# A graph-attention layer: edge bytes turned in 32x32 word blocks on VectorE, both masks from one ScalarE square

### Which function is being tuned?

```python
h = relu(layernorm(x))
Wh = h @ W.T
s1, s2 = Wh @ a1, Wh @ a2
e = leaky_relu(s1[:, None] + s2[None, :], 0.2)
e = where(adj == 0, -1e9, e)
out = x + softmax(e, axis=1) @ Wh
```

### Which lines change?

- The adjacency is loaded in units of 32 rows by 8192 columns; each quarter of the columns lies on 32 partitions (four transfers of 256 KB a unit in place of one of 1 MB for 128 partitions). x is loaded in the same order of nodes.
- VectorE computes the edges of a unit in one instruction of 128x2048 as fp8e4 bytes, with s2 read from PSUM, and turns the bytes as f32 words in blocks of 32x32 (128x512 words) into SBUF. TensorE's transposes of edges go.
- ScalarE reads the turned bytes as fp8e5 and squares them with a scale and a bias into int16; the two bytes of each int16, read as fp8e5, are the positive and the negative mask. VectorE's mask passes go. The masks are constants other than 1, which the row factors divide out. The products now have fp8e5 masks against f16 weights.
- Steps are of one row tile and 2048 columns; there are still 256, of 32 matmuls each. There are four mask buffers where there were two.
- The first stage is new: VectorE's batch statistics in place of sums and squares, normalisation on GpSimd, s1 and s2 spread by matmuls with patterns. No edges are computed before it ends. The first two row tiles are worked interleaved, and the low halves of the weights are shared between VectorE (positive) and GpSimd (negative).

```diff
-                sp.dma_start(adj_sb[k % NADJ][:], adj_v[g, :, :, k * ACOLS:(k + 1) * ACOLS])\
-                  .then_inc(adj_in[k % NADJ], 16)
+                for q in (0, 2, 1, 3):
+                    sp.dma_start(adj_sb[j % UPG][q * UR:(q + 1) * UR, :], adj_v[p * UPP + j, q])\
+                      .then_inc(adj_in[j % UPG], 16)
...
-                    last = nc.vector.scalar_tensor_tensor(
-                        out=edge[s % NE][:, i * ACOLS:(i + 1) * ACOLS], in0=s2row[:, s * ACOLS:(s + 1) * ACOLS],
-                        scalar=s1_now[:, i:i + 1], in1=adj_sb[s % NADJ][:, i, :].bitcast(U32),
-                        op0=ALU.add, op1=ALU.mult, saturate=False)
+                nc.vector.scalar_tensor_tensor(out=edge[slot][:], in0=s2_all, scalar=s1_now[gl][:, slot:slot + 1],
+                                               in1=adj_sb[slot][:].bitcast(U32), op0=ALU.add, op1=ALU.mult,
+                                               saturate=False).then_inc(edge_ready, 1)
...
-                        last = nc.tensor.transpose(turned16[s % NE][:, o:o + P],
-                                                   pairs[s % NE][:, (i * ST // 2 + t) * P:(i * ST // 2 + t + 1) * P],
-                                                   ident16[:])
+                nc.vector.transpose(turned[gl][:].rearrange("p (b u r) -> p u b r", u=UPG, r=UR)[:, slot],
+                                    edge[slot][:].bitcast(F32).rearrange("p (b w) -> p b w", w=UR))\
+                    .then_inc(unit_turned, 1)
...
-                nc.scalar.activation(sign[s % NB].rearrange("q (b k i) -> q b k i", k=2, i=P),
-                                     turned8[s % NE].rearrange("q (b i k) -> q b k i", k=2, i=P), ACT.Sign)\
-                    .then_inc(step_out, 1)
...
-                last = nc.vector.tensor_scalar(posm[s % NB], sign[s % NB], 0.0, None, ALU.max)
-                    last = nc.vector.tensor_scalar(negm[s % NB], sign[s % NB], -1.0, 0.0, ALU.mult, ALU.max)
+                nc.scalar.activation(masks[i % NB].rearrange("p (b k i) -> p b k i", k=4, i=P),
+                                     turned[gl][:].bitcast(E5)[:, s * ST * P:(s + 1) * ST * P]
+                                     .rearrange("p (b i k) -> p b k i", i=P, k=4), ACT.Square,
+                                     scale=MASK_SCALE, bias=mask_bias[:]).then_inc(step_masked, 1)
...
-                            last = nc.tensor.matmul(acc[:, 2 * i + m, 0:2 * F1], mask[b][:, o:o + P],
-                                                    w16[:, s * ST + t, m, :, :],
+                mask_of = masks[i % NB].bitcast(E5).rearrange("p (t i m) -> p t m i", i=P, m=2)
+                        last = nc.tensor.matmul(acc[:, 2 * gl + m, 0:2 * F1], mask_of[:, t, 1 - m], w16[:, s * ST + t, m, :, :],
+                                                start=(s == 0 and t == 0), stop=(s == SPG - 1 and t == ST - 1))
...
+            def pair(r, p):
+                for j in range(UPP):
+                    wait_edges(r, p, j)
+                    if j < 2:
+                        turn(r, p - 1, UPP - 2 + j)
+                    else:
+                        turn(r, p, j - 2)
+                    edges(r, p, j)
...
+                        if j == 3:
+                            sums_out(r, p - 2, 1)
+                        if j == 5:
+                            factors(r, p - 2)
+                    if j == 7:
+                        sums_out(r, p - 1, 0)
```

More of the change, by code:

```diff
@@ L54 @@
 TINY = 1e-20
+GRID = 1536.0
+UNIT = 2.0 ** 23
+HALF = 2.0 ** -14 * UNIT
+EDGE = 2.0 ** 15
+MASK_BIAS = (1280.0 ** 0.5 - 173.0 ** 0.5) / 2
+MASK_SCALE = (1280.0 ** 0.5 + 173.0 ** 0.5) / 2 / EDGE
+POS_ONE = 1.25 * 2.0 ** -14
+NEG_ONE = -1.25 * 2.0 ** -4
 XT = 8
-NADJ = 4
-ACOLS = 1024
 GT = 2
[L60 to L64, removed]
+UR = 32
+UPG = P // UR
+UPP = GT * UPG
+NQ = 4
+ST = 16
+NB = 4
 def build_gat(nc, x, adj, W, a, out):
@@ L70, in build_gat @@
     NX = NT // XT
-    NG = NT // GT
+    NP = NT // GT
     NS = NT // ST
-    CG = N // ACOLS
+    QC = N // NQ
+    NBLK = QC // P
     F1 = F + 1
[L75 to L86, removed]
+    FX = F + 3
+    C1, C2 = F + 1, F + 2
+    SPG = NS
+    BATCHES = [(0, 1), (1, 3), (3, 5), (5, 7), (7, 8)]
+    FIRST = [(0, 0), (0, 1), (0, 2), (1, 0), (1, 1), (1, 2), (0, 3), (1, 3)]
+    adj_v = adj.rearrange("(u r) (q c) -> u q r c", r=UR, q=NQ)
+    x_v = x.rearrange("(q b w k) f -> q w b (k f)", q=NQ, b=NBLK, k=4)
+    x_g = x.rearrange("(g t p) f -> g p t f", t=GT, p=P)
+    out_v = out.rearrange("(g t p) f -> g p t f", t=GT, p=P)
     with ExitStack() as ctx:
@@ L93, in sem, with early_tile @@
             return ctx.enter_context(nc.semaphore(name))
[L96 to L123, removed]
+        adj_sb = [sb(f"adj_sb{i}", [P, QC], I32) for i in range(UPG)]
+        edge = [sb(f"edge{i}", [P, QC], E4) for i in range(4)]
+        turned = [sb(f"turned{i}", [P, NBLK * P], F32) for i in range(GT)]
+        masks_all = sb("masks", [P, NB, ST * P], I16)
+        masks = [masks_all[:, i, :] for i in range(NB)]
+        wh = sb("wh", [P, NT, FX], F32)
+        s1rep = sb("s1rep", [P, NT * UPG + UPG], F32)
+        w16_all = sb("w16", [P, NT * 2 * 2 * F1], F16)
+        w16 = w16_all[:].rearrange("p (t m k f) -> p t m k f", m=2, k=2, f=F1)
+        early = w16_all[:].bitcast(F32)
+        x_sb = early[:, 0:NT * F].rearrange("p (t f) -> p t f", f=F)
+        at = [NT * F]
+        def early_tile(*shape):
             size = 1
@@ L126, in floats @@
                 size *= k
[L127 to L148, removed]
@@ new lines, in build_gat @@
+        in_16 = early_tile(16)
+        in_8 = early_tile(8)
+        same_q = early_tile(P)
+        to_rep = early_tile(4, P).rearrange("p (k m) -> p k m", m=P)
+        to_nat = early_tile(4, P).rearrange("p (k m) -> p k m", m=P)
+        rep_in = early_tile(4, NT * UPG).rearrange("p (k m) -> p k m", m=NT * UPG)
+        nat_in = early_tile(4, NT).rearrange("p (k m) -> p k m", m=NT)
+        dm, sm, vs, sq, ms, var, sd, y0, y1, y2, rstd, nmr, ns2 = (early_tile(NT) for _ in range(13))
+        off_grid = early_tile(NT, 2).rearrange("p (t c) -> p t c", c=2)
@@ new lines, in build_gat @@
+        on_grid = early_tile(NT, 2).rearrange("p (t c) -> p t c", c=2)
+        assert at[0] <= NT * 2 * F1
+        hT = [turned[0][:, i * XT * P:(i + 1) * XT * P] for i in range(2)]
+        spread_in = masks_all[:, :, :].rearrange("p b c -> p (b c)").bitcast(F32)
+        shared = sb("shared", [P, 3 * XT * F1], F32)
+        w32 = [shared[:, i * XT * F1:(i + 1) * XT * F1].rearrange("p (t f) -> p t f", f=F1) for i in range(3)]
+        part, both = (shared[:, i * GT * 2 * F1:(i + 1) * GT * 2 * F1].rearrange("p (t f) -> p t f", f=2 * F1)
+                      for i in range(2))
@@ new lines, in _, with mask @@
+            for c in range(1, NX):
+                relu_out(c)
+                for b, (begin, end) in enumerate(BATCHES):
+                    if b > 1 and begin == c + 2:
+                        root(b)
+                wh_out(c - 1)
+            wh_out(NX - 1)
+            def mask(r, p, gl, s):
+                i = step_index(r, p, gl, s)
+                n = (r * NP + p) * GT * SPG + i
+                if s == 0:
+                    act.wait_ge(unit_turned, (r * NP + p) * UPP + (gl + 1) * UPG)
+                wait(act, step_summed, n - NB + 1)
+                nc.scalar.activation(act_carrier[:, i:i + 1], mask_bias[:], ACT.Copy)
+                nc.scalar.activation(masks[i % NB].rearrange("p (b k i) -> p b k i", k=4, i=P),
+                                     turned[gl][:].bitcast(E5)[:, s * ST * P:(s + 1) * ST * P]
+                                     .rearrange("p (b i k) -> p b k i", i=P, k=4), ACT.Square,
+                                     scale=MASK_SCALE, bias=mask_bias[:]).then_inc(step_masked, 1)
@@ new lines, in store, with high @@
+            def store(r, p):
+                act.wait_ge(new_ready, r * NP + p + 1)
+                act.dma_start(out_v[p], res).then_inc(out_stored, 16)
+            def high(r, k):
+                t = slice(k * XT, (k + 1) * XT)
+                for m, source in enumerate((w32[0], w32[1 + k % 2])):
+                    act.wait_ge(w32_ready[m], r * NX + k + 1)
+                    nc.scalar.activation(w16[:, t, m, 0, :], source, ACT.Copy).then_inc(whigh_ready[m], 1)
+            def pair(r, p):
+                for gl in range(GT):
+                    for s in range(SPG):
+                        if gl == 0 and s == 2 and is_first(r, p - 1):
+                            sums_out(r, 0, 0)
+                            load_old(r, 0)
+                        mask(r, p, gl, s)
+                        if gl == 0 and s == 1 and not isinstance(p, int):
+                            store(r, p - 2)
+                            load_old(r, p - 1)
+                    if gl == 0:
+                        sums_out(r, p - 1, 1)
+                    else:
+                        sums_out(r, p, 0)
```

(258 more changed lines are left out.)

640 lines of the change are left out of this document (261 added, 379 removed).

### What does the profiler show before the change?

One profiled execution on the slowest core, in us unless ns is written; L12 is line 12 of the kernel. 1 busy time (PEld: TensorE's weight loads), 2 busy tenths in 40 slices (PEclk: granted clock), 3 DMA queues, 4 the chain that ended last, 5 costly groups with the idle time before them and its releaser, 6 DMA issues.

```text
span 1202.6 us, 27862 instructions
## 1 busy us (share of the span) xinstructions
PE 1091.6 (91%) x10517; PEld 958.5 (80%) x10517; DVE 1135.7 (94%) x1703; ACT 593.1 (49%) x752; POOL 264.3 (22%) x204
## 2 busy tenths in 40 slices
PE   3554669999999999999999999999999999999997
PEld 2543458888888888888888888888888888888886
DVE  3975999999999999999999999999999999999994
ACT  3555455445455445545445544544554454554452
POOL 2535641111111111111111111111111111111112
PEclk8797789999999999999999999999999999999999
DMA  8120358888888888888888888888888888888870
GB/s 281 36 79 28 117 167 263 261 260 262 254 264 262 264 278 260 256 274 261 257 259 256 268 258 257 277 263 262 268 262 260 263 258 255 264 261 266 277 226 16
DMA packets 83269, 281.38 MB, mean 234 GB/s; under 512 B 5296, under 2 KB 17712, under 8 KB 83248
## 3 DMA queue, kind: packets, MB, share of 16 engines
q1 hardware_dynamic: 74000, 272.71, 72.1%
q10 hardware_dynamic: 9216, 8.39, 2.0%
q0 software_dynamic: 32, 0.00, 0.0%
HBM read 276.89 MB, written 4.19 MB: 234 GB/s over the span
## 4 chain that ended last, share of the span: by engine, by line
issue 79%; POOL 10%; DVE 7%; PE 2%; POOLq 1%; DMA 1%; ACT 0%; SPq 0%; DVEq 0%; ACTq 0%
POOL shared L350 4%; POOL shared L361 3%; DVE shared L555 2%; POOL shared L353 2%; DVE shared L635 1%; DVE shared L644 1%; DVE w L533 1%; PE acc L746 1%; DVE wh L526 1%; DMA w<-in_x_dram 1%; PE turned L755 1%; DVE w L502 0%; POOL w L331 0%; PE acc L786 0%; POOL w L323 0%
## 5 line engine op out<-in xcount | busy, mean ns | idle before, releaser
L805 PE MATMUL acc<-w,shared 128*128 128x258 f16 x8192 | 966.6, 275 | 34.4 <-DVE shared L653 20.0
L805 PEld LDWEIGHTS acc<-w,shared 128*128 128x128 f16 x8192 | 791.7, 98 | 155.1 <-ACT shared L444 21.3
L555 DVE SCALAR_TENSOR_TENSOR shared<-s2row,s_now,adj_sb 128x1024 fp8e5<-128x1024 f32 x512 | 681.9, 1370 | 0.1
L431 ACT ACTIVATE act_carrier<-ident 128x1 f32<-128x1 bf16 x256 | 51.4, 201 | 469.8 <-PE turned L766 465.9
L433 ACT ACTIVATE shared<-turned 128x2048 bf16<-128x2048 fp8e5 x128 | 238.2, 1861 | 0.0
L433 ACT ACTIVATE sign<-turned 128x2048 bf16<-128x2048 fp8e5 x128 | 237.9, 1859 | 0.0
L350 POOL TENSOR_TENSOR shared<-shared 128x258 f32<-128x258 f32 x32 | 51.1, 1596 | 638.4 <-DVE shared L653 638.4
L766 PE MATMUL turned<-ident,shared 128*128 128x128 bf16 x2048 | 155.5, 219 | 12.3 <-DVE shared L555 10.7
L766 PEld LDWEIGHTS turned<-ident,shared 128*128 128x128 bf16 x2048 | 134.6, 97 | 21.7 <-DVE shared L555 12.4
L646 DVE TENSOR_SCALAR shared<-sign 128x2048 f16<-128x2048 bf16 x124 | 101.1, 815 | 0.0
L644 DVE TENSOR_SCALAR shared<-sign 128x2048 f16<-128x2048 bf16 x128 | 92.8, 725 | 2.7 <-PE acc L805 2.7
(11 more groups left out here) (93 smaller groups left out, 322.4 us busy)
## 6 DMA issues: line engine op xcount, KB each, us to landing
adj_sb<-in_adj_dram SPq DMA_DIRECT2D x256, 1024.0 KB, 5.7
w<-in_x_dram SPq DMA_DIRECT2D x8, 512.0 KB, 8.5
old<-in_x_dram ACTq DMA_DIRECT2D x32, 128.0 KB, 3.2
out_dram<-shared ACTq DMA_DIRECT2D x32, 128.0 KB, 1.7
w<-in_L_gnn_W_dram SPq DMA_DIRECT2D x1, 64.0 KB, 1.9
a_sb<-in_L_gnn_a_dram POOLq DMA_DIRECT2D x1, 1.0 KB, 6.5
```

The source lines that it names most:

```text
L431: nc.scalar.activation(act_carrier[:, s:s + 1], ident16[:, 0:1], ACT.Copy)
L555: last = nc.vector.scalar_tensor_tensor(out=edge[s % NE][:, i * ACOLS:(i + 1) * ACOLS], in0=s2row[:, s * ACOLS:(s + 1) * ACOLS], scalar=s1 ...
L805: last = nc.tensor.matmul(acc[:, 2 * i + m, 0:2 * F1], mask[b][:, o:o + P], w16[:, s * ST + t, m, :, :], start=(s == 0 and t == 0), stop=( ...
```

### How fast was the old version?

| | |
|---|---|
| median of three runs | 1207.14 us |
| span of the profiled execution | 1202.6 us (the page gives no device time of its own for it; the runs took 1204.08 to 1207.16) |
| PE busy | 1091.6 us, 91% |
| DVE busy | 1135.7 us, 94% |
| ACT busy | 593.1 us, 49% |
| POOL busy | 264.3 us, 22% |
| L805 PE products, 128x258 f16 | x8192, 966.6 us |
| L766 PE transposes, 128x128 bf16 | x2048, 155.5 us |
| L555 DVE edges, 128x1024 | x512, 681.9 us, mean 1370 ns |
| L644, L646 DVE masks, 128x2048 | x475 in four forms, means 681 to 815 ns |
| L433 ACT sign, 128x2048 | x256, means 1859 and 1861 ns |
| L371 POOL low halves, 128x1032 | x16, 44.7 us, mean 2811 ns |
| DMA queue q1 (x, adjacency) | 272.71 MB, 72.1% of 16 engines |

### What was predicted before the run?

TensorE should bind alone at 29.0 us a group: 100 + 48 + 31 x 29.0 + 16 = 1063, plus 4, gives 1067 us. Likely 1030 to 1125, the upper part for VectorE or DMA binding at 30 us a group.

### Faster or slower?

Change in run time: +5.4%.

The changed kernel takes 1270.24 us, the median of four runs (1267.97 to 1276.91), against 1207.15 us before. The ratio is 1.0542, with a 95% interval of 1.0511 to 1.0573: it is 5.4% slower. The forecast was 1067 us.

The account below looks back on a forecast made before the run.

Parts of the forecast that it names:

- DMA must move the same bytes in 29.0 us: Each 256-row group: the DMA share of 0.83 at 32.7 us scales to 0.94 at 29.0 us, tight but open.
- TensorE would bind alone, at 29.0 us a group: Each 256-row group, turns gone: 8 x 3.58 us of products plus about 0.4 us at the edge, against roughly 32.7.
- VectorE would need 28.5 us a group: Each group: eight edges at most 20.3 us, eight turns about 5, sums and factors 3; barely below TensorE.
- The first products at 100 us and 48 us for the first group: Front: weights' low halves shared with VectorE, two groups interleaved; start near 100 instead of 105.04, then 48 us instead of 70.
- The end, 16 us as now: After the last group: 16 us to the kernel's end, taken as unchanged.
- The sum of 1067 us: Whole kernel: 100 + 48 + 31 x 29.0 + 16 = 1063, plus 4 us between profiled span and median.
- The strongest way to the other side: VectorE turns at half an edge's rate or worse, edges 1.37 us per 1024: 34.5 us a group, near 1237; slower 0.07.

### Why was the prediction wrong?

The main cause of the 5.4% is one part of the change: each adjacency transfer writes 32 neighbouring partitions in place of all 128. The queue then gives 246 GB/s with DMA busy 1.03 of the time, where it had given 262 at 0.83 and about 410 when it ran alone. A group of 256 rows must bring 8.65 MB, and at that rate this takes 35.2 us, more than the 32.9 that a group took before. With the same transfers written to every fourth partition, and all else left, the changed kernel took 1072.95 us, 11% less than the kernel before; with the narrow transfers put alone into the kernel before, that kernel took 1276.4 us in place of the 1206.54 measured beside it.

Point by point:

- *DMA must move the same bytes in 29.0 us, a share of 0.94, "tight but open".* This is the step that failed. The sum took the share of before, 0.83, and scaled it by time, as if a byte kept its price. The price depends on where a transfer writes: by the median packet, 8 KB took 527 ns where two packets of 4 KB had taken 318, and 309 once the same packets went to every fourth partition. The range did allow for DMA binding, but at 30 us a group; it bound at 35.2, and 6.2 us more in each of 31 groups bring the forecast's own sum to 1259 us. The diff showed the new destination, four blocks of 32 partitions, and the prediction read it as the same bytes. With the destinations spread, the share at 304 GB/s was 0.87, where scaling 0.83 at 262 GB/s gives 0.96: for transfers that reach everywhere the scaling was even on the safe side.
- *TensorE would bind alone, at 29.0 us a group.* Wrong in the changed kernel, where it was busy 90.34 of 100 us; right once the transfers were spread, where it was busy 100.00 and did the 32 products of a step in 3.58 us (ScalarE's masks, released by it, start at 602.96 and 606.54 in that run), thus 28.6 us a group.
- *VectorE would need 28.5 us a group, with edges of at most 2.54 us and turns that stream a word like an edge element.* Right in kind and somewhat high (its own terms add up to 28.4): edges of 128x2048 took 2.31 us, and turns of 128x512 words 0.71 where the time of an edge element gives 0.64. With the transfers spread, VectorE was busy 87.16 of 100 us, thus 24.9 us a group of 28.6.
- *The first products at 100 us and 48 us for the first group.* Too short. In the changed kernel the products start at 107.93 and those of the second group at 173.81, 66 us later. The prediction saw GpSimd pacing this stretch; VectorE was the fuller engine already before, busy 75.5 us from 100 to 180 us against GpSimd's 44.7. In the changed kernel it was busy 39.41 of 40 us from 100 to 140, with half of the low halves and half of the scaling in its queue beside the edges. TensorE's timeline of the changed kernel there, which answers to the two starts in the kernel before, 105.04 and 175.02:

```profile
107.93 6.54 PE L897 MATMUL acc<-w,masks 128*128 128x258 f16 x32 [15.67 <-ACT masks L436]
120.06 5.64 PE L897 MATMUL acc<-w,masks 128*128 128x258 f16 x32 [5.59 <-ACT masks L436]
134.74 5.16 PE L897 MATMUL acc<-w,masks 128*128 128x258 f16 x32 [9.03 <-ACT masks L436]
149.68 20.49 PE L897 MATMUL acc<-w,masks 128*128 128x258 f16 x160 [9.78 <-ACT masks L436]
173.81 11.44 PE L897 MATMUL acc<-w,masks 128*128 128x258 f16 x101 [3.64 <-ACT masks L436]
```

The products come in bursts, with waits of 3.6 to 10 us for masks between them. ScalarE, which makes the masks, waited from 92 to 172 us for VectorE: 27.4 us for scaled weights, which it rounds in the same queue, and 7.1 for turns. That this is what held the masks is read from these waits; no run tested it. These are VectorE's costliest groups by line from 92 to 172 us (count, busy us, mean ns):

```profile
L650 DVE SCALAR_TENSOR_TENSOR edge<-s2row,s_now,adj_sb 128x2048 fp8e4<-128x2048 f32 x13 | 30.1, 2313 | 0.0
L683 DVE TENSOR_TENSOR shared<-wh,escale 128x1032 f32<-128x1032 f32 x7 | 16.6, 2367 | 0.7
L691 DVE TENSOR_TENSOR w<-shared,w 128x1032 f16<-128x1032 f32 x8 | 15.8, 1970 | 5.4 <-ACT w L462 5.4
```

- *The end, 16 us as now.* The end was shorter than that before too: the kernel before finishes its last products at 1194.0 of 1202.6 us, 8.6 us from the end, and the changed kernel 9.5. This made up for part of the front.
- *The sum of 1067 us.* With DMA out of the way, the transfers written to every fourth partition, it was nearly met, 1072.95, but in part by luck. The second group started at 171.81 us where the sum has 148, a front about 24 us too short; a group took 28.7 us, so 0.3 us too much was counted 31 times; and the end was 6.5 us too long. The errors mostly cancel. The group, which is most of the time, was read well on the compute side; its supply was not.
- *The strongest way to the other side was a slow turn on VectorE, about 1237 us.* The time did end on that side, by another way. That way needed 1.2 us for a turn and 2.74 for an edge of 2048; they took 0.71 and 2.31. ScalarE and TensorE did wait for VectorE in the changed kernel, but VectorE itself stood idle 53.2 of 200 us for the adjacency before its turns.

The Trainium skill, "SBUF — State Buffer", section "Door 1: The DMA port swizzle (why `[64,N]` ≈ `[32,N]`)", says that SBUF, the memory of 128 partitions that these transfers write, has 16 ports for DMA, that partitions 0 to 31 reach eight of them and 32 to 63 the same eight, and gives about 218 GB/s for eight ports and 436 for all. Where the adjacency loads ran alone, this case comes near both figures: about 410 GB/s with wide transfers, and 224 with narrow ones sent to the four blocks of 32 partitions in their order, so two in a row on partitions 0 to 63 and two on 64 to 127. With these halves alternating it was 253, more than the figure for eight ports. The steady stretch goes the same way: with two in a row the kernel took 1336.9 us at 231 GB/s, a single run, in place of 1270.24 at 246. The runs show that the destination decides; that it does so through ports is the account of the Trainium skill, which no trace here shows directly.

The section "Can I just issue two DMAs to hit both halves?" of the same page of the Trainium skill gives two transfers on the two halves a gain of 6% over a single one, and says that only one transfer over all 128 partitions reaches all ports. The 246 GB/s against 231 with the other order, 6.5% apart, are a gain of that size, though both runs use both halves. In the second point the measurement differs: transfers of 32 partitions each, four apart, gave 304 GB/s without being the limit, and 379 from 20 to 30 us, where they ran alone. The small gain did not hold everywhere either: the narrow transfers put into the kernel before, whose packets are 4 KB, gave 323 GB/s alone and fell to 246 only in steady work. Why the alternating halves stop at 246 GB/s no run took apart.

### What carries over to other kernels?

When a change alters the shape of a transfer, price it anew: here a share of busy DMA time did not carry over once the transfers kept to other destination partitions. The first microseconds, in which loads run alone, give a first warning, 253 GB/s in place of about 410 here; but they can flatter, since the narrow transfers in the kernel before gave 323 alone and 246 in steady work, so the steady stretch has to be measured too. The same bytes on every fourth partition cost nothing that bound. When several engines and DMA stand close to their limits, relieving two of them does not help if the same edit makes the third dearer than all of them were.

### What did the runs show of the hardware?

GpSimd became faster without being touched. These are the same addition at the end of a group, of 128x258 f32, in the lists of costliest groups of the two pages. Before:

```profile
L350 POOL TENSOR_TENSOR shared<-shared 128x258 f32<-128x258 f32 x32 | 51.1, 1596 | 638.4 <-DVE shared L653 638.4
```

After:

```profile
L366 POOL TENSOR_TENSOR shared<-shared 128x258 f32<-128x258 f32 x32 | 20.6, 642 | 755.2 <-DVE shared L696 755.2
```

It takes 642 ns where it took 1596. Between the two, VectorE's edges came to read s2 from PSUM, TensorE's result memory, in place of SBUF, and its mask passes over SBUF went. The transfers are not the reason: with the narrow transfers put alone into the kernel before it took 1482 ns, and with every fourth partition as destination in the changed kernel 645. The section "SBUF: two separate sides" of the page "SBUF — State Buffer" of the Trainium skill says that VectorE, in an operation with two SBUF inputs or in a mode that uses two ports, and GpSimd lock each other out of a shared pair of ports for a whole instruction; in the case of two inputs, only a GpSimd operation that reads SBUF. The change in this addition goes with that, but no run here isolated it.

TensorE's granted clock was 1.00 from 600 to 700 us with the transfers spread, where TensorE did not pause, and 0.94 in the changed kernel, where it paused between row tiles. The 0.94 is a mean over its two levels, 2.4 and 1.2 GHz. After a pause of 1.31 us the 128 products from 615.00 took 14.47 us, with the clock at 1.00 from 610 to 630; after one of 3.26 us those from 632.73 took 16.05, with the clock at 0.83 from 630 to 640. The group still took the 35.1 us that its bytes need.
